# GAT segment maximum over tiles: from a TensorE round trip to VectorE block transposes, one step earlier

## The diff under test

The carry lane goes, so 32 lanes remain, and the carry between groups is kept in `carry` and joined to the first tile of each head. VectorE itself turns the end values into a row with a block transpose, scans, and turns the starts back with another; `line_up` and `hand_back` are gone from TensorE. The whole maximum of step v + 2 is done in step v (`maximum`), where before only the part within tiles was. ScalarE scales the odd rows of v + 1 in step v. The scores move ahead of the placing and scaling in VectorE's step, TensorE's step is in another order, and the flags are loaded three steps ahead. The lane tables of the front stage are made for 32 lanes.

```diff
--- before.py
+++ after.py
-LANES = HEADS * (G + 1)
+LANES = HEADS * G
...
         seg = [scratch(P + 1, LANES) for u in range(2)]
-        run = [scratch(2 * LANES, 1) for u in range(2)]
-        state = scratch(2 * LANES, 1)
-        ends = scratch(2 * P, LANES)
-        start_at = scratch(1, LANES)
+        run = [scratch(2 * LANES + 1, 1) for u in range(2)]
+        BACK = P - 1 + LANES
+        ends = scratch(BACK + P, LANES)
+        finals = scratch(2 * LANES, LANES)
+        state = scratch(3 * LANES, LANES)
+        starts = scratch(3 * LANES, LANES)
+        carry = [scratch(HEADS, 1) for u in range(2)]
...
+            sp.wait_ge(fd_ready, 1)
+            load_seg(2, 0)
...
-                if ahead >= 2:
-                    sp.wait_ge(diff_ready, v + 1)
-                    load_seg(v + 2, r % 2)
+                if ahead >= 3:
+                    sp.wait_ge(fd_ready, v + 2)
+                    load_seg(v + 3, 1 - r % 2)
...
-            exponentials(0, 0, 0)
-
-            def step(quad, r, ahead):
-                v = quad * 4 + r
-                u = r % 2
-                if ahead >= 2:
-                    copy_hotT(v + 2)
-                if ahead >= 4:
-                    group = stage_sources(nc, act, m, v + 4, idx[r], idx_ready)
+            def scale_odd_rows(v, r):
                 act.wait_ge(ex_ready, v * 2 + 2)
                 for k in range(1, G, 2):
                     for h in range(HEADS):
@@ -1625,11 +1605,24 @@
                         ins = nc.scalar.activation(head_rows(r, k, h), head_rows(r, k, h), ACT.Copy,
                                                    scale=zg[r][:, at:at + 1])
                 ins.then_inc(rows_act_ready, 1)
+
+            exponentials(0, 0, 0)
+            scale_odd_rows(0, 0)
+
+            def step(quad, r, ahead):
+                v = quad * 4 + r
+                u = r % 2
+                if ahead >= 2:
+                    copy_hotT(v + 2)
+                if ahead >= 1:
+                    exponentials(v + 1, (r + 1) % 4, 1 - u)
                 act.wait_ge(part_summed, v + 5)
                 act.wait_ge(summed, v + 1)
                 nc.scalar.copy(sums, ps_part[:, 0:D + HEADS]).then_inc(sums_ready, 1)
                 if ahead >= 1:
-                    exponentials(v + 1, (r + 1) % 4, 1 - u)
+                    scale_odd_rows(v + 1, (r + 1) % 4)
+                if ahead >= 4:
+                    group = stage_sources(nc, act, m, v + 4, idx[r], idx_ready)
...
-            def line_up(v):
-
-                pe.wait_ge(ends_ready, v + 1).then_inc(pe_go, 1)
-                for k in range(2):
-                    at = slice(k * LANES, (k + 1) * LANES)
-                    ins = nc.tensor.matmul(lv[:, at], ends[:, P - 1 + k:P + k], m.perm[:, at],
-                                           start=(k == 0), stop=True, skip_group_check=True)
-                ins.then_inc(lv_ready, 1)
-
-            def hand_back(v):
-
-                pe.wait_ge(state_ready, v + 1).then_inc(pe_go, 1)
-                for k in range(2):
-                    ins = nc.tensor.matmul(ini[:, k:k + 1], state[:, k * LANES:(k + 1) * LANES], m.ident[0:1, 0:1],
-                                           start=(k == 0), stop=True, skip_group_check=True)
-                ins.then_inc(ini_ready, 1)
...
@@ -1806,29 +1780,25 @@
                 v = quad * 4 + r
                 u = r % 2
                 if ahead >= 1:
-                    line_up(v + 1)
+                    transpose_max(v + 1)
                 tile_sums(v, r, 0).then_inc(half_summed, 1)
-                if ahead >= 1:
-                    hand_back(v + 1)
+                tile_sums(v, r, 1).then_inc(part_summed, 1)
                 if ahead >= 2:
                     spread_er(v + 2)
                 if ahead >= 3:
                     block_er(v + 3, (r + 3) % 4, quad * 16 + (16 if r == 0 else 32))
-                tile_sums(v, r, 1).then_inc(part_summed, 1)
-                if ahead >= 1:
-                    transpose_max(v + 1)
+                factors(v, u)
                 if r == 0:
                     spread(quad)
+                if ahead >= 2:
+                    transpose_scores(v + 2, u)
+                window_sums(v, u)
                 if r >= 2 and layer == 0:
                     table(quad, r - 2)
                 if r == 2 and layer == 1:
                     to_rows(quad)
                 if ahead >= 3:
                     transpose_hot(v + 3, (r + 3) % 4)
-                if ahead >= 2:
-                    transpose_scores(v + 2, u)
-                factors(v, u)
-                window_sums(v, u)
...
                 dve.wait_ge(eT_ready, v + 1)
                 dve.wait_ge(seg_in[u], loaded)
-                V.tensor_tensor_scan(ends[:, 0:P], seg[u][:, 0:P], eT, start_at, ALU.add, ALU.max)
-                V.tensor_tensor_scan(ends[:, 2 * P - 1:P - 1:-1], seg[u][:, P:0:-1], eT[:, ::-1], LOW, ALU.add, ALU.max
+                V.tensor_tensor_scan(ends[:, 0:P], seg[u][:, 0:P], eT, LOW, ALU.add, ALU.max)
+                V.tensor_tensor_scan(ends[:, BACK + P - 1:BACK - 1:-1], seg[u][:, P:0:-1], eT[:, ::-1], LOW, ALU.add, ALU.max
                                      ).then_inc(ends_ready, 1)
 
             def over_tiles(v, u):
 
-                dve.wait_ge(lv_ready, v + 1)
-                V.tensor_tensor_scan(state[:, 0:LANES], run[u][:, 0:LANES], lv[:, 0:LANES], LOW, ALU.add, ALU.max)
-                V.tensor_tensor_scan(state[:, 2 * LANES - 1:LANES - 1:-1], run[u][:, 2 * LANES - 1:LANES - 1:-1],
-                                     lv[:, 2 * LANES - 1:LANES - 1:-1], LOW, ALU.add, ALU.max).then_inc(state_ready, 1)
+                dve.wait_ge(ends_ready, v + 1)
+                V.transpose(finals, ends[:, P - 1:P - 1 + 2 * LANES]).then_inc(finals_ready, 1)
+                dve.wait_ge(finals_ready, v + 1)
+                entries = finals[0:1, 0:LANES:G]
+                V.scalar_tensor_tensor(entries, carry[u], run[u][:, 2 * LANES:], entries, ALU.add, ALU.max).then_inc(carried, 1)
+                V.tensor_tensor_scan(state[0:1, 3 * LANES - 2:2 * LANES - 1:-1], run[u][:, 2 * LANES - 1:LANES:-1],
+                                     finals[0:1, 2 * LANES - 1:LANES:-1], LOW, ALU.add, ALU.max).then_inc(back_ready, 1)
+                dve.wait_ge(carried, v + 1)
+                V.tensor_tensor_scan(state[0:1, 1:LANES + 1], run[u][:, 0:LANES], finals[0:1, 0:LANES], LOW, ALU.add, ALU.max
+                                     ).then_inc(state_ready, 1)
+                dve.wait_ge(state_ready, v + 1)
+                V.tensor_copy(carry[1 - u], state[0:1, G:LANES + 1:G]).then_inc(kept, 1)
+                dve.wait_ge(back_ready, v + 1)
+                V.memset(state[0:1, 2 * LANES + G - 1:3 * LANES - 1:G], LOW)
+                dve.wait_ge(kept, v + 1)
+                V.tensor_copy(state[0:1, 0:LANES:G], carry[u]).then_inc(placed, 1)
+                dve.wait_ge(placed, v + 1)
+                V.transpose(starts, state).then_inc(init_ready, 1)
 
             def into_tiles(v, u):
 
-                dve.wait_ge(ini_ready, v + 1)
-                V.tensor_copy(ends[:, P - 1:P + 1], ini).then_inc(init_ready, 1)
                 dve.wait_ge(init_ready, v + 1)
-                V.tensor_tensor_scan(top, seg[u][:, 0:P], eT, ends[:, P - 1:P], ALU.add, ALU.max).then_inc(fwd_ready, 1)
-                V.tensor_tensor(start_at, ends[:, P - 1:P], m.lane_low[:], ALU.add)
-
-            def finish_tiles(v, u):
+                V.tensor_tensor_scan(top, seg[u][:, 0:P], eT, starts[:, 0:1], ALU.add, ALU.max).then_inc(fwd_ready, 1)
                 dve.wait_ge(fwd_ready, v + 1)
-                V.tensor_tensor_scan(top[:, ::-1], seg[u][:, P:0:-1], top[:, ::-1], ends[:, P:P + 1], ALU.add, ALU.max
-                                     ).then_inc(max_ready, 1)
+                V.tensor_tensor_scan(top[:, ::-1], seg[u][:, P:0:-1], top[:, ::-1], starts[:, 2 * LANES:2 * LANES + 1],
+                                     ALU.add, ALU.max).then_inc(max_ready, 1)
                 dve.wait_ge(max_ready, v + 1)
-                V.scalar_tensor_tensor(fd[u][:, :], ends[:, P - 1:P], seg[u][:, 0:1], top[:, 0:1],
-                                       ALU.add, ALU.subtract)
+                V.scalar_tensor_tensor(fd[u][:, :], starts[:, 0:1], seg[u][:, 0:1], top[:, 0:1],
+                                       ALU.add, ALU.subtract).then_inc(fd_ready, 1)
+
+            def maximum(v, u, loaded):
+                within_tiles(v, u, loaded)
+                over_tiles(v, u)
+                into_tiles(v, u)
...
                 if ahead >= 1:
-                    over_tiles(v + 1, 1 - u)
+                    differences(v + 1, 1 - u)
                 scale_first(v - 1, 1 - u, base)
                 add_window(v - 1, 1 - u, base)
+                if r < 3:
+                    slot.base = load_base(dve, m, v)
                 if r == 0:
                     denominators(slot.n, quad, quad * 4 + 2)
```

(67 more changed lines are left out.)

## What the kernel has to compute

```python
z = (x @ W).reshape(n, HEADS, ODIM)                  # 4 heads of 64
el = jnp.sum(z * al, axis=-1)
er = jnp.sum(z * ar, axis=-1)
e = leaky_relu(el[src] + er[dst])
e_max = jax.ops.segment_max(e, dst, num_segments=n)
ex = jnp.exp(e - e_max[dst])
denom = jax.ops.segment_sum(ex, dst, num_segments=n)
msg = z[src] * (ex / denom[dst])[:, :, None]
out = elu(segment_sum(msg, dst, num_segments=n) + x + b)
```

## Where the time went without the edit

| what | us |
|---|---|
| median of 3 runs | 3503.8 (3502.65 to 3505.15) |
| the profiled execution | 3513.29, its span 3511.5 |
| PE (TensorE) busy | 2915.2 (83%) |
| POOL (GpSimd) busy | 2587.7 (74%) |
| DVE (VectorE) busy | 2422.1 (69%) |
| ACT (ScalarE) busy | 1731.2 (49%) |
| gathers of both GAT layers, L1663, mean of one (x1664) | 1.007 |
| span of GAT layer 1, four steps (one quad) | 41.8 |

### Profiler output for the unedited kernel

The page is one execution under the profiler, slowest core; times in us unless marked ns, Lnnn a source line. Parts: engine busy times, 40 slices in busy tenths (PEclk is TensorE's granted clock), DMA queues, the critical chain, the costliest instruction groups (busy, mean ns, idle before and its releaser), DMA issues. The chain is left out here.

```text
span 3511.5 us, 79152 instructions
## 1 busy us (share of the span) xinstructions
PE 2915.2 (83%) x20620; PEld 1852.6 (53%) x20621; DVE 2422.1 (69%) x7011; ACT 1731.2 (49%) x6334; POOL 2587.7 (74%) x2630
## 2 busy tenths in 40 slices
PE   7788888888888768888888888885888888888887
PEld 5455555555555535555555555553555555554554
DVE  7677777777777646666666666664666666666666
ACT  5333333333333245565565565654556565555655
POOL 7677777777777567777777777746777777777774
PEclk9898898988998855555555555555555555555555
DMA  7444444444444344444444444434444444444443
GB/s 240 151 127 130 127 126 128 131 128 127 130 130 126 110 112 122 122 123 122 123 123 125 122 122 123 124 99 110 124 123 124 124 123 123 124 126 130 124 123 93
DMA packets 241742, 442.79 MB, mean 126 GB/s; under 512 B 83665, under 2 KB 134933, under 8 KB 241567
## 3 DMA queue, kind: packets, MB, share of 16 engines
q0 software_dynamic: 119808, 334.13, 34.8%
q1 hardware_dynamic: 121887, 108.14, 10.1%
HBM read 381.95 MB, written 60.10 MB: 126 GB/s over the span
## 5 line engine op out<-in xcount | busy, mean ns | idle before, releaser
L1663 POOL DMA_INDIRECT nodes<-z_rows,scratch x1664 | 1675.3, 1007 | 594.6 <-issue 468.1
L1101 POOL DMA_INDIRECT scratch<-h_rows,scratch x832 | 838.5, 1008 | 264.6 <-issue 245.4
L1625 ACT ACTIVATE nodes<-nodes 128x64 f32<-128x64 f32 x3328 | 816.6, 333 | 0.2 <-issue 0.2
L1739 PE MATMUL ge_part<-nodes,scratch 128*32 128x260 f32 x3328 | 450.4, 633 | 81.3 <-ACT nodes L1625 81.3
L1145 PE MATMUL ce_part<-nodes,scratch 128*32 128x128 f32 (+1 forms) x6656 | 315.9, 338 | 80.7 <-DVE nodes L1251 80.5
L1251 DVE TENSOR_TENSOR nodes<-ce_w,scratch 128x768 f32<-128x768 f32 x416 | 376.7, 947 | 0.0
L1125 PE MATMUL ce_w<-fc_sb,scratch 64*128 64x256 f32 x1664 | 271.5, 451 | 97.4 <-ACT scratch L1020 97.4
L1929 DVE TENSOR_TENSOR nodes<-nodes 128x512 f32<-128x512 f32 x416 | 271.3, 693 | 66.6 <-ACT nodes L1609 66.6
L1145 PEld LDWEIGHTS ce_part<-nodes,scratch 128*32 128x32 f32 x6656 | 202.6, 122 | 188.5 <-DVE nodes L1251 97.6
L1125 PEld LDWEIGHTS ce_w<-fc_sb,scratch 64*128 64x128 f32 x1664 | 166.1, 214 | 226.1 <-issue 200.2
L1883 DVE TENSOR_TENSOR scratch<-nodes,ge_er 128x32 f32<-128x32 f32 x208 | 39.4, 189 | 354.2 <-DMA nodes<-z_rows,scratch 351.9
(11 more groups left out here) (267 smaller groups left out, 5127.3 us busy)
## 6 DMA issues: line engine op xcount, KB each, us to landing
nodes<-z_rows,scratch POOLq DMA_INDIRECT x1664
nodes<-hT SPq DMA_DIRECT2D x56, 256.0 KB
scratch<-h_rows,scratch POOLq DMA_INDIRECT x832
z_rows<-scratch SPq DMA_DIRECT2D x28, 264.0 KB
z_rows<-nodes SPq DMA_DIRECT2D x28, 264.0 KB
hT<-scratch SPq DMA_DIRECT2D x28, 256.0 KB
hT<-nodes SPq DMA_DIRECT2D x28, 256.0 KB, 3.0
nodes<-x_rows SPq DMA_DIRECT2D x28, 256.0 KB, 3.6
```

Of the source, the lines that this page charges most:

```text
L1101: nc.gpsimd.indirect_dma_start(xg[u][:, i * D:(i + 1) * D], None, m.h_rows, bass.IndirectOffsetOnAxis(ap=idx[r][:, k:k + 1], axis=0)).then ...
L1625: ins = nc.scalar.activation(head_rows(r, k, h), head_rows(r, k, h), ACT.Copy, scale=zg[r][:, at:at + 1])
L1663: nc.gpsimd.indirect_dma_start(zg[r][:, k * ZW:(k + 1) * ZW], None, m.z_rows[layer], bass.IndirectOffsetOnAxis(ap=idx[r][:, k:k + 1], axis ...
L1739: ins = nc.tensor.matmul(ps_part[j * TW:(j + 1) * TW, 0:D + HEADS], one_hot(r, k), zg[r][:, k * ZW:k * ZW + D + HEADS], start=(q == 0), st ...
```

## A guess before measuring

The prediction took GpSimd's back-to-back gathers to bound both GAT layers; 3503.8 us less 4 us at fill and drain gave 3500 us, with a range of 3478 to 3520 us.

## Measured

The changed kernel takes 3467.03 us (median of 6 runs, 3462.14 to 3469.71) against 3504.48 us for the kernel before (6 runs, 3498.14 to 3511.0).

The account below looks back on a forecast made before the run.

Parts of the forecast that it names:

- The pace-maker: Both GAT layers: GpSimd's back-to-back gathers set the pace, a step of 8 taking 10.44 us with stretched gathers.
- VectorE can pay for the longer chain: VectorE's GAT loop: added operations cost about 4 us a quad, against 6 us of landing and 3.3 of line-up waits.
- Fill and drain, 4 us: Start and end of each GAT layer, where the round trip is waited for: 2 us off each, 4 in all.
- the round trip: VectorE's wait for the line-up on TensorE: removed, up to 78.5 us of waiting in a layer, showing only at fill and drain.
- The stretch of the gathers: GAT gathers, stretched from 953 to 1007 ns, about 90 us: new VectorE operations can move that some 10 us either way.

## Review

### Why the forecast had the right bound and the wrong size

**The main cause.** The change made the kernel 37.5 us faster (3504.48 to 3467.03 us) because GpSimd's gathers, which set the pace of both GAT layers, are held up less by VectorE's operations with two SBUF inputs. The sum of the 1664 gathers fell from 1675.3 to 1639.5 us, 35.8 us, their mean from 1007 to 985 ns. With the two scalings and the two compares replaced by reductions that read one input (the even rows then stay unscaled and the one-hots zero), the kernel in the old order took 3425.04 us and the one in the new order 3419.55 us: the lead shrank to 5.5 us, with gathers of 955 and 957 ns. What is left of the lead is of the size of the 4.0 us by which the waits ahead of the gathers fell in the two kernels.

**The pace-maker: right.** The forecast said that GpSimd's gathers run back to back and that no wait of its exceeds its gap of 0.3 us inside the layers. That holds before and after, and with reciprocals that nothing uses added ahead of the scalings: when these cost 87 and 141 us, the whole loss lay in the duration of the gathers, none in waits.

**VectorE can pay for the longer chain: right.** The forecast put the added dependent operations at 1.0 us a step. VectorE's busy time rose by 216.3 us (2422.1 to 2638.5), 1.04 us for each of 208 steps, and the time did not follow it. The 166.2 us that it had stood ahead of the scan over the tiles went away without a gain, as forecast.

**Fill and drain, 4 us: right in size, the reason not shown.** The forecast took 2 us off each layer for the round trip that is waited for at its ends. The idle time ahead of the gathers fell by 4.0 us (594.6 to 590.6); 4.5 us of that order is in the one wait between the layers (49.1 to 44.6 us). The time from the last gather to the end didn't move (38.6 and 38.5 us), so the drain gave nothing.

**The stretch of the gathers, "some 10 us either way": this is the step that failed.** The forecast named the stretch (1007 ns against a median of 953, about 90 us in all) and put it down to what other engines do, but treated it as noise around an unchanged mean. It was the largest term that the change could move: 89.5 us over the median before, 53.7 after. What the gathers wait for could have been read from the trace of the kernel before: one that comes, 0.13 us after its start, while VectorE holds it out with a long operation on two SBUF inputs ends 0.82 to 0.83 us after that operation. How far the new order would move this could not: two forecasts of shifted scalings, made from the traces with this rule, said 15 to 35 us faster and 8 to 25 us slower, and the kernels came out 87 and 141 us slower. The change left the number and length of these operations nearly as they were (two scalings of 0.69 us, a compare of 0.41 us and one of 0.27 us a step), but moved them in the step: the exponentials are now ready before the scaling's turn comes, so it isn't held by ScalarE any more (66.6 us before, none after). Before, 90 gathers waited 461 ns for the second scaling and 47 waited 266 ns for the first, 54.0 us in all; after it was 52 with 158 ns and 140 with 189 ns, 35.0 us. The compares cost 32.1 us before and 11.1 after, and most of that fall is 39 gathers (19.9 us) that had waited through the first compare and the second, of which 3 are left.

**How much of this is luck.** Nothing in the change aims at this meeting. One memset of a single element ahead of the scaling in the changed kernel gave 22 us back (3489.06 us), with gathers of 1000 ns. So a change of order on VectorE here has a spread of tens of microseconds that its work doesn't explain, and the forecast's term of 10 us was too small: the change moved the gathers' sum by 35.8 us, the memset by 24.2. Which part of the change moved the meeting, the earlier exponentials or the maximum done as a whole, was not tried apart; both trace and runs speak for the meeting as such. That it came out as a gain and not as a loss is luck: the forecast had no reason for either sign.

**A page that bears on it.** The Trainium skill, "SBUF — State Buffer", section "Who interferes with whom", says that a VectorE instruction with two SBUF inputs contends with a GpSimd instruction that reads SBUF, and that the second to come waits for the first to end. The traces agree where the gather is the second to come: 0.82 to 0.83 us from the end of the operation to the end of the gather, and 77.6 us less for the old order when the second input is gone. The same section infers that `tensor_tensor` doesn't hold up the making of a DMA's descriptors; for these indirect gathers, whose row numbers lie in SBUF, the measurement decides otherwise.

### What to carry to other kernels

When GpSimd's gathers set the pace, compare their mean with their median: the difference times their number (here 54 ns x 1664 = 90 us, of which 86 lay at VectorE's scalings and compares) bounds what VectorE's operations on two SBUF inputs can cost. It moved by 36 us with this change and by 24 us with one memset, so it belongs in the width of the range. Where it is large, try to take it away rather than shorten a path that isn't the bound: the old kernel without these operations was 77.6 us faster, twice what this change brought. How to keep their work without the second SBUF input (an operand from PSUM, another engine) was not tried here. And a trace's waits laid at a shifted time over the gathers foretell little: both forecasts made so were missed.

### What the runs showed of the hardware

- A gather is held at its start only: one that has passed its first 0.13 us runs its 0.95 us whatever VectorE does next.
- An operation doesn't hold it from its recorded start on. At the scalings of the kernel before, gathers whose point of 0.13 us lay up to 0.17 us into the first one went through, and from 0.18 us on they waited.
- The backward scan from two SBUF tensors holds it too. Of 111 gathers of the kernel before with their point in it (L1914, 36x128), 19 came in its first 0.21 us and 82 in its last 0.07 us, too early or too late to wait; the 10 between ended 0.76 to 0.77 us after the scan, and so did 2 in the changed kernel and 20 in the one with the memset (60 to 130 ns each).
- An operation with one input in PSUM doesn't: none of 52 gathers at least 0.2 us into the window's addition of 128x256 after the change, and none of 37 in a product of 128x512 (L1965) before, took over 957 ns.
- A `tensor_scalar` of 128x128 from SBUF to SBUF (L845) does: all 18 gathers at least 0.2 us into it ended 0.83 us after it.
- A chain of short operations can hold it as one: 39 gathers of the kernel before came in the subtraction of 128x8 or the compare of 128x128 and waited for the end of the compare of 128x256 behind them.
- Two scalings in a row let a gather in between them in the kernels before and after, though the second is recorded as starting 0.08 us before the first ends. Behind one reciprocal of 4x31 or two of 4x20 elements the pair runs 0.08 us shorter and keeps the gather out until its end: the longest gathers took 2.1 to 2.3 us, and the kernel 87 to 146 us more.
- VectorE's 32x32 block transposes took 0.23 us for 32x64 and 0.27 us for 32x96.
